# Five order strings of a hand-scheduled attention and mixture-of-experts kernel are laid anew

### What is the reference?

```
attn = jnp.einsum('bqd,bkd->bqk', q * scale, k)
attn = (attn.reshape(B * nh, H, W, H, W) + rel_h[:, :, :, :, None] + rel_w[:, :, :, None, :])
attn = jax.nn.softmax(attn.reshape(B * nh, H * W, H * W), axis=-1)
out = jnp.einsum('bqk,bkd->bqd', attn, v)
```

### What was edited?

The strings of five names are replaced; all else is as it was. Every string keeps its number of S, T, V, c and n and the order of each kind among themselves; what changes is how the kinds are interleaved, and the number of W.

```
-WITH_A1_L0 = "ScScScWTcScScScWTcScScVcScScTWcScScSVccVccccc"
-WITH_A1_L1 = "ScScTWScTWcScWSVccTccScccScVcWcVWcccccccc"
-WITH_A2 = "ScScTWScTWcScWSVWcTWcScScVcV"
-WITH_A3_L2 = "ScScTWScTWcScnWSVWcTWcnScnSnVnVnnnnnn"
-WITH_A3_L0 = "ScScScWTcnScnWScSccnTWSnSnVnSnSnTnSnSSVnV"
+WITH_A1_L0 = "SScWcScTcScWWScScTccScSVcScScWTWcWcSccSVScccVccc"
+WITH_A1_L1 = "ScScTWSccSTWcWScVTcccScccScVcWcVWcccccccc"
+WITH_A2 = "ScSTcWSccTSWcWSVcTSccScVcV"
+WITH_A3_L2 = "ScScTWSccTSWcnVScWTcWnSWcnSVnnnnVnnWnn"
+WITH_A3_L0 = "SccScSWTcSWWnWcSWncScTcnSnSnSnSVSTnnSnSVnnV"
```

### What does the profiler show before the change?

One profiled execution on the slowest core, in us unless ns is written; L12 is line 12 of the kernel. 1 busy time (PEld: TensorE's weight loads), 2 busy tenths in 40 slices (PEclk: granted clock), 3 DMA queues, 4 the chain that ended last, 5 costly groups with the idle time before them and its releaser, 6 DMA issues.

```text
span 1775.3 us, 33627 instructions
## 1 busy us (share of the span) xinstructions
PE 1599.5 (90%) x14458; PEld 1230.6 (69%) x14458; DVE 770.2 (43%) x1918; ACT 542.0 (31%) x828; POOL 152.9 (9%) x189
## 2 busy tenths in 40 slices
PE   6889998899998899998899989998899899899898
PEld 5667766677766677766677669996566567667566
DVE  4243444334444323444324443323664554564553
ACT  1233232243232233232233232112343344343332
POOL 1000000000001000000012110102020020000000
PEclk9899999999999889999889998999999899899999
DMA  9400000000000000000000044762000000000000
GB/s 308 188 1 1 1 1 1 1 2 1 1 1 1 1 1 1 1 1 1 1 7 22 14 130 122 224 181 88 1 19 1 10 12 8 10 1 1 10 1 10
DMA packets 28694, 61.72 MB, mean 35 GB/s; under 512 B 4473, under 2 KB 20828, under 8 KB 26915
## 3 DMA queue, kind: packets, MB, share of 16 engines
q1 hardware_dynamic: 19860, 49.45, 8.7%
q0 software_dynamic: 3072, 6.30, 1.1%
q10 hardware_dynamic: 5616, 3.84, 0.7%
HBM read 37.74 MB, written 21.82 MB: 34 GB/s over the span
## 4 chain that ended last, share of the span: by engine, by line
PE 76%; DVE 15%; ACT 5%; issue 2%; DMA 1%; SPq 0%; POOL 0%; ACTq 0%; DVEq 0%; POOLq 0%
PE ps L542 65%; DVE neg L1670 6%; PE ps L770 3%; ACT ring L1162 2%; PE ps L659 2%; PE ps L717 1%; DVE neg L1668 1%; PE ps L614 1%; PE ps L985 1%; PE ps L573 1%; DVE moms L1733 1%; PE ps L602 1%; DVE qm L1683 1%; DVE neg L1667 1%; DVE att L1579 1%
## 5 line engine op out<-in xcount | busy, mean ns | idle before, releaser
L1162 ACT ACTIVATE ring<-ps 128x1024 f32<-128x1024 f32 (+1 forms) x240 | 232.9, 981 | 425.6 <-PE ps L542 351.1
L1670 DVE TENSOR_REDUCE neg<-ps 128x4 f32<-128x1024 f32 x192 | 234.6, 1225 | 243.5 <-PE ps L542 243.5
L542 PE MATMUL ps<-kz,qt 32*128 32x256 f32 x1152 | 168.0, 417 | 45.9 <-DVE negp L1662 22.6
L542 PE MATMUL ps<-qm,kz 32*128 32x256 f32 x1152 | 168.6, 428 | 4.4 <-ACT pkp L1162 2.4
L542 PEld LDWEIGHTS ps<-kz,qt 32*128 32x128 f32 x1152 | 94.2, 193 | 85.3 <-DVE neg L1670 32.0
L542 PE MATMUL ps<-ident 128*128 128x256 f32 x380 | 123.4, 412 | 10.3 <-DMA lw<-in_lw 9.7
L1441 POOL TENSOR_TENSOR rstds<-ves,nhalf 128x2 f32<-128x2 f32 x56 | 39.4, 703 | 1079.6 <-DVE ves L1740 1079.6
L542 PE MATMUL ps<-rw,relt 32*128 32x256 f32 (+1 forms) x864 | 126.4, 396 | 0.7 <-ACT xt L1205 0.7
L542 PE MATMUL ps<-xt,lw 97*128 97x256 f32 x416 | 107.4, 407 | 4.3 <-ACT xp L1248 1.8
L542 PEld LDWEIGHTS ps<-qm,kz 32*128 32x128 f32 x1152 | 94.1, 199 | 23.7 <-issue 12.5
L542 PE MATMUL ps<-ring,v 128*32 128x256 f32 (+1 forms) x1536 | 104.1, 382 | 3.3 <-ACT ring L1162 3.3
(11 more groups left out here) (285 smaller groups left out, 2746.2 us busy)
## 6 DMA issues: line engine op xcount, KB each, us to landing
rw<-in_moe SPq DMA_DIRECT2D x39, 384.0 KB, 3.7
rows_by_expert<-late SPq DMA_DIRECT2D x8, 1536.0 KB, 20.9
rw<-rows_by_expert SPq DMA_DIRECT2D x39, 96.0 KB, 3.0
rows_by_expert<-zone ACTq DMA_DIRECT2D x39, 96.0 KB, 3.6
lw<-in_moe SPq DMA_DIRECT2D x1, 1920.0 KB, 7.4
out<-xall SPq DMA_DIRECT2D x4, 384.0 KB, 2.6
lw<-in_lw SPq DMA_DIRECT2D x2, 720.0 KB
fc<-in_fc SPq DMA_DIRECT2D x2, 576.0 KB
```

The lines of the kernel that those rows point to most:

```text
L542: return pe.matmul(o, w, m, start=start, stop=stop)
L1162: act.activation(dst, src, ACT.Exp).then_inc(*q.adds("exp_done"))
L1670: ins = dve.tensor_reduce(at, ps[:, b:b + 2, :].rearrange("p j (f k) -> p j f k", f=2), AX.X, ALU.max, negate=True)
```

### How fast was the old version?

| | us |
|---|---|
| median of 3 executions | 1790.08 |
| lowest and highest | 1780.48, 1795.63 |
| the profiled execution | 1777.15 |
| its span, first to last instruction | 1775.3 |
| from its first `WITH_A1_L0` to the end of its last `WITH_A3_L2` | 977.54 |
| TensorE busy in that stretch | 882.31 |

### What was predicted before the run?

The prediction took TensorE's work plus its short waits, and clock lost behind them, as the bound. Order 36 and clock 27 us, together 63, turned the profiled 1777.15 into 1714; 12.9 us for the median gave 1727, range 1702 to 1764.

### What happened to the run time?

Run time went down by 4.8%.

The changed kernel takes 1695.47 us (median of 4 executions, 1686.49 to 1698.66), the kernel before 1788.46 (4 executions, 1780.48 to 1795.63). The ratio is 0.9517, with a 95% interval of 0.9475 to 0.9559: 93.0 us less. The profiled execution after took 1692.6 us, with a span of 1690.8, so 84.5 us less span than before.

What follows compares the result with a forecast made beforehand.

Steps and rivals of the forecast that it cites:

- What bounds the kernel: TensorE's work, busy 90% of the span, plus its short waits, mostly for maxima, and clock lost in some strings.
- The order, 36 us: Over the five strings, waits removed by reordering less the unread products that fall into none: 36 us saved.
- The walks: Step-by-step estimates, string by string, of the waits left in the new order, each from the token that feeds it.
- The clock: In `WITH_A3_L0`, `WITH_A1_L0` and the last `WITH_A3_L2`, 40 us lost to reduced clock; two thirds, 27 us, regained.
- the half for `WITH_A1_L0`: Part of the 27 us clock gain: the clock falls of `WITH_A1_L0` lose half of their cause.
- The clock stays as it is: Rival: clock falls move to other waits and cost as much, only the order's 36 us remain; 1754 us, chance 0.22.
- DVE's queue takes it back: Rival: c4 before T1's addition lengthens S4's wait by 1.69 us in 16 attentions, 27 us; 1781 us, chance 0.11.
- The W taken out held the clock: Rival: `WITH_A2` with two unread products fewer falls to half clock, 16 falls of 3.4 us; 1808 us, chance 0.05.

Runs made afterwards that it cites:

- e3: Kernel before with only `WITH_A3_L0` replaced by its new string; 1750.91 us, one execution.
- e7: Kernel before with only `WITH_A1_L0` replaced by its new string; 1752.30 us, one execution.
- e1: Changed kernel with all unread products (W) taken out of the five new strings; median 1752.21 us of four executions.
- e10: Changed kernel with unread products added in `START_A`, `WITH_B1_NEXT` and ahead of waits in the second phase's first chain steps; 1676.91 us, ratio 0.9460.
- e6: Changed kernel with c4 moved back behind T1 in `WITH_A1_L1`, `WITH_A2` and `WITH_A3_L2`; 1696.01 us, one execution.
- e5: Changed kernel with the two unread products behind V0 and T2 put back into `WITH_A2`; 1697.55 us, one execution.
- e4: Kernel before with only `WITH_A2` replaced by its new string; 1789.64 us, one execution.
- e8: Changed kernel without the three unread products between S3 and S4 of `WITH_A3_L0`; 1701.41 us, one execution.
- e12: e10 without the three unread products between S3 and S4 of `WITH_A3_L0`; 1683.99 us, ratio 0.9459.

### Why the prediction came out as it did

**What bounds the kernel: right.** The waits named are those that went. A turn's idle time was to fall from 25.8 us to some 16; by the first six rows after it is 4.85 + 2.37 + 1.26 + 1.30 + 1.19 + 3.20 = 14.2.

**The order, 36 us: right, 37.8 measured.** By string, from the first turn's rows:

| string | predicted | measured | working |
|---|---|---|---|
| `WITH_A1_L0` | 1.8 | 2.1 | 60.28 - 58.20 |
| `WITH_A1_L1` | 1.05 | 1.07 | 48.87 - 47.80 |
| `WITH_A2`, L1 | 1.7 | 1.65 | 30.35 - 28.70 |
| `WITH_A2`, L2 | 1.3 | 1.38 | 25.08 - 23.70 |
| `WITH_A3_L2` | 1.35 | 1.67 | 34.87 - 33.20 |
| `WITH_A3_L0` | 2.9 | 3.6 | idle 7.73 - 3.20, less two W of 0.45 |

Taken times their turns these rows make some 40 us, more than the 37.8 of the whole stretch, because waits of before that lay at half clock were shorter. The walks hold: S1 stands 1.22 (1.1 was said), c2 0.87 and 0.99 (0.9 and 1.0), nothing stands for ACT before S11, V0 of `WITH_A3_L2` has 0.33 (0.25), and S4 of `WITH_A3_L0` lost its 1.75. In `WITH_A1_L0` the new waits are 4.85 us (4.9), and the 0.3 us between forecast and measurement are the price of three W, 0.45 for 0.54. Two walks named the wrong instruction, and it cost little. In `WITH_A1_L1` S3's maximum does not end "last in that queue": DVE takes it at 157.01, ahead of T1's addition (158.15), and S4 waits for the addition. And in `WITH_A2` for L2 it is T0 that stands 0.49 for S1's maximum (225.35), not S2 for the addition; before, S2 had stood 0.48 there, so the sum is the same.

**The clock: the term that was mis-sized.** "I take two thirds, 27 us: the falls of `WITH_A3_L0` lose their cause, those of `WITH_A1_L0` half of it." All of it went, 38.8 us, and no changed string has a stretch at 0.50. For `WITH_A3_L0` the cause was seen by half: in the trace of before each of the three has two falls of 6.8 us, one behind S4's 1.75 and one, in the first turn from 333.9 us, just behind S11's 1.22, and the change took both waits away. That a string's falls go when its own waits are cut or filled was right (e3 and e7), but the half for `WITH_A1_L0` was a guess about waits of about 1 us, and it was too cautious: e7 has that string at 0.99 to 1.00 in all four turns. What the prediction did not price at all is what the W hold. It counted them as a cost inside the order and gave the clock's gain to the shorter waits alone; e1, the new order without W, has 0.94 over the stretch and shows a cost of 4 us and 48 us of clock kept.

**The sum over the program.** The prediction ended at the last changed string. The 7.9 us behind it, most of them the tail of a fall that began inside, were in no term. And "the median of the runs lies 12.9 us above" the profiled execution was carried over as if it were a constant. It goes with the clock too. The record has no clock for the four runs of before, but on the chip of e10 eleven executions of that kernel go from 1763.33 us at a mean granted clock of 0.960 to 1805.24 at 0.934, a spread of 42 us; the four runs of after have 0.973 to 0.981 and spread over 12 us, and their median lies only 2.9 us above the profiled execution. The miss is then 1.8 (order) + 11.8 (clock) + 7.9 (behind) + 10.0 (median) = 31.5 us. The last two terms are why the range failed: its low end took all 40 us of clock and 45 of order, more than the two came to, but nothing behind the last string and no scatter that shrinks with the clock's falls.

**The rivals.** *The clock stays as it is* falls: 1.00 in every row. The Trainium skill, page "TensorE: Matmul & The Clock Gate", section "A second HAM failure mode: psum-queue depth-cycling", was weighed there. Its rule, that frequent short idle times between groups of matmuls can set the clock swinging, agrees with e1, where waits of at most 1.5 us cost 48 us of clock. It does not say that the changed kernel would escape: there 54.7 us of idle time, in waits of at most 1.22 us, cost no clock. *DVE's queue takes it back* falls by e6, with the opposite sign. *The W taken out held the clock* falls for the changed kernel by e5; in e4, with the old `WITH_A3_L0` behind the new `WITH_A2`, the whole stretch was longer, so its price was not absurd, but one execution inside the scatter does not show it.

What stays open is why the same wait of 1.32 us opens a fall in the first turn of e8 and of e12 and in no later one, and whether in e3 and e4 it was the new string or scatter that moved the falls of the old ones.

### What carries over to other kernels?

Read the clock column beside the waits: where PE is the bound, a wait can cost several times itself (in e8 1.32 us ahead of S4 go with a string that is 4.1 us longer), so a change of order must be priced in clock as well as in idle time, the scatter between runs with it. First shorten the waits by order, then fill those that stay with products that nobody reads; inside a wait they are nearly free here (107 of them cost 4 us and held 48), and filling one place can let the fall move to the next long wait, so go on until the column shows 1.00. A new string's length can be taken over from a trial of that string alone; the clock of the strings beside it can't (e3, e4).

### What was not expected of the hardware?

- One 128x256 product of the identity costs 0.45 us with work behind it (e5), less than the 0.54 and 0.63 between its start and the next one.
- Without the unread products one `WITH_A3_L0` ran at a mean granted clock of 0.70 and took 63.34 us instead of 47.2 (e1), although no wait there is longer than 1.32 us; in the trace one stretch at 0.50 within it, from 544.1 us, lasts 37.5 us.
- Identical strings with identical waits differ in the clock: 1.32 us ahead of S4 led to 0.50 in the first turn and to 1.00 in the other two, in e8 and again in e12.
